# The mixture's expert tiles: 39 of 128 sorted rows instead of 23 of 256

## What was changed

The rows of an expert tile go from 256 to 128, and what is derived from them follows: `SLOTS` from 23 to 39, and `R = ROWS // P`, the number of 128-row blocks in a tile, from 2 to 1. The weight pack of one tile and the depth of the ring stay.

```diff
-ROWS = 256
+ROWS = 128
 SLOTS = TOKENS // ROWS + EXPERTS - 1
```

## The computation

```python
probs = softmax(xt @ gate_w)                       # xt: tokens x 128, 8 experts
gate_val, expert_idx = max(probs), argmax(probs)
oh = one_hot(expert_idx, 8)
he = gelu(einsum('etd,edf->etf', einsum('te,td->etd', oh, xt), W1) + b1)   # f = 512
ye = einsum('etf,efd->etd', he, W2) + b2
moe_out = einsum('te,etd->td', oh, ye) * gate_val
rm = gelu(xt @ rW1 + rb1) @ rW2 + rb2
coef = softmax(xt @ coef_w + coef_b)
return x + moe_out * coef[:, 0:1] + rm * coef[:, 1:2]
```

## The kernel as it stood

| what | value |
|---|---|
| median of the runs | 1741.59 us |
| the profiled execution, its own time | 1741.02 us |
| its span in the profile | 1738.8 us |
| PE busy over the span | 1442.2 us (83%) |
| DVE busy | 1341.9 us (77%) |
| ACT busy | 1136.7 us (65%) |
| POOL busy | 602.2 us (35%) |
| first `go_up` matmul to last `go_down` matmul, first layer of the two | 546.0 to 635 us, roughly |
| the same in the last layer | 1626.0 to 1712.3 us |
| 1645 to 1665 us: PE busy, granted clock, DMA share, GB/s | 20.00 of 20 us, 1.00, 0.70, 227 |

### Profiler output for the unedited kernel

One profiled execution on the slowest core, in us unless ns is written; L12 is line 12 of the kernel. 1 busy time (PEld: TensorE's weight loads), 2 busy tenths in 40 slices (PEclk: granted clock), 3 DMA queues, 4 the chain that ended last, 5 costly groups with the idle time before them and its releaser, 6 DMA issues. The chain is left out here.

```text
span 1738.8 us, 32586 instructions
## 1 busy us (share of the span) xinstructions
PE 1442.2 (83%) x12048; PEld 631.5 (36%) x12048; DVE 1341.9 (77%) x1982; ACT 1136.7 (65%) x1634; POOL 602.2 (35%) x898
## 2 busy tenths in 40 slices
PE   1569999999798966479999999447999999979894
PEld 1312222222766953212222223321222222367793
DVE  6789999997662237899999996789999999665223
ACT  6438898888342424359888986534888988743341
POOL 4442323322134553522232331243323323115454
PEclk9969999999698987869999999686999999969897
DMA  8521222221022751522222211062222221102375
GB/s 229 190 97 45 78 73 74 71 56 23 1 66 94 217 154 38 193 73 60 73 70 70 72 48 22 1 217 72 58 73 73 71 67 53 23 1 74 122 223 161
DMA packets 102456, 151.07 MB, mean 87 GB/s; under 512 B 23471, under 2 KB 71871, under 8 KB 101558
## 3 DMA queue, kind: packets, MB, share of 16 engines
q1 hardware_dynamic: 91178, 139.45, 26.0%
q0 software_dynamic: 11136, 9.72, 1.9%
HBM read 98.41 MB, written 51.26 MB: 86 GB/s over the span
## 5 line engine op out<-in xcount | busy, mean ns | idle before, releaser
L963 DVE TENSOR_REDUCE maxes<-f_att_ring 128x2 f32<-128x1024 f32 x512 | 605.7, 1219 | 27.2 <-PE f_att_ring L846 5.3
L1012 ACT ACTIVATE f_att_probs<-f_att_ring 128x1024 f32<-128x1024 f32 x512 | 518.7, 1025 | 64.0 <-PE f_att_ring L867 56.1
L887 PE MATMUL f_att_ps_o<-f_att_probs,v 128*9 128x256 f32 x4096 | 320.5, 386 | 3.4 <-DVE f_att_inverse L953 3.2
L963 DVE TENSOR_REDUCE maxes<-a_att_ring 128x2 f32<-128x1024 f32 x256 | 302.7, 1219 | 13.3 <-PE a_att_ring L846 2.4
L1012 ACT ACTIVATE a_att_probs<-a_att_ring 128x1024 f32<-128x1024 f32 x256 | 259.3, 1025 | 31.6 <-PE a_att_ring L867 27.7
L846 PE MATMUL f_att_ring<-k_stack,q_stack 48*128 48x512 bf16 x1024 | 207.2, 404 | 63.2 <-PEq L1517 29.2
L867 PE MATMUL f_att_ring<-q_stack,k_stack 51*128 51x512 bf16 x1024 | 203.6, 394 | 1.9 <-DVE maxes L963 1.9
L887 PE MATMUL a_att_ps_o<-a_att_probs,v 128*9 128x256 f32 x2048 | 160.0, 385 | 1.7 <-DVE a_att_inverse L953 1.6
L1332 ACT ACTIVATE f_moe_hidden<-f_moe_psh,f_moe_weights 128x256 f32<-128x256 f32 x184 | 76.7, 470 | 126.8 <-PE f_moe_psh L1279 122.8
L846 PE MATMUL a_att_ring<-k_stack,q_stack 48*128 48x512 bf16 x512 | 103.6, 403 | 36.3 <-PEq L458 19.3
L1489 POOL DMA_INDIRECT done_dram<-f_moe_rows_out,f_moe_row_token x92 | 90.4, 983 | 105.7 <-DVE f_moe_rows_out L1451 91.7
(11 more groups left out here) (198 smaller groups left out, 1908.6 us busy)
## 6 DMA issues: line engine op xcount, KB each, us to landing
f_moe_weights<-in_mlp SPq DMA_DIRECT2D x46, 578.0 KB, 3.8
q_stack<-q_dram SPq DMA_DIRECT2D x96, 96.0 KB
k_stack<-k_dram SPq DMA_DIRECT2D x96, 96.0 KB
v<-v_dram SPq DMA_DIRECT2D x24, 288.0 KB, 5.8
q_dram<-f_proj_part SPq DMA_DIRECT2D x16, 384.0 KB, 2.7
k_dram<-f_proj_part SPq DMA_DIRECT2D x16, 384.0 KB, 2.5
q_stack<-q_dram SPq DMA_DIRECT2D x96, 64.0 KB
k_stack<-k_dram SPq DMA_DIRECT2D x96, 64.0 KB
```

The source lines that it names most:

```text
L887: last = pe.matmul(ps_o[32 * g:32 * g + VW, j % 2, q], v_sb[b % 2][:, kt, 4 * j + g, :], probs[:, (8 * j + 2 * kt + g // 2) % PROBS, g % 2 ...
L963: dve.tensor_reduce(by_pair[:, quarter, :, c], ring_slot("queries", r * UNITS + w), AX.X, ALU.max).then_inc(q_maxed, 1)
L1012: act.activation(probs[:, v % PROBS], ring_slot("keys", b * UNITS + v), ACT.Exp, scale=SCALE).then_inc(exp_done, 1)
```

## Measured

New time over old: 1.0326, so slower.

With 39 tiles of 128 rows the kernel takes 1797.2 us (median of 4 runs, 1796.4 to 1800.6) beside 1741.2 us for the kernel before, measured with it: a ratio of 1.0326, interval 1.0311 to 1.034, so it is 56 us slower. The profiled execution has a span of 1795.5 us (before: 1738.8).

A forecast was written before the change was run, and what follows sets the result against it. The prediction took the ring's latency to bound the expert tiles at 2.8 us each: 39 take 109 us, 23.4 more per layer, less 1.3 at its end. Twice 22 us on 1741.6 gave about 1786 us, 1762 to 1815 in 8 cases of 10.

The forecast's parts named there:

- TensorE's work per tile halves: Expert tiles of both ffn layers: TensorE's time falls from 3.73 us a tile to an estimated 1.87, 73 us for 39 tiles.
- The limit turns into latency loops: Expert tiles: the ring's latency takes over as the limit, in one loop through the weights and one through the store.
- packs' loop: From `move_out` through the weight pack's issue and landing to a later tile's `move_out`: three tiles a turn, 2.6 us a tile.
- Store loop: From `move_out` through the result's store to the copy two tiles on that waits for it: 2.65 us a tile.
- supplement for traffic: Both loops: more bytes per us and waits in two in-order engines lengthen them, so 2.8 us a tile was taken.
- Two loops: Expert tiles: the only latency loops counted were weights at 2.6 us a tile and store at 2.65 us a tile.
- The end of each layer gives back 1.3 us: End of each ffn layer: one scatter less saves 1.3 us.
- The way to the other side: Expert tiles: loads overlap, TensorE paces at 1.9 us, each layer saves about 13 us, 1715 us; chance of faster 0.09.
- the 380 GB/s: Expert tiles: rate needed to move about 710 KB per 128-row tile every 1.87 us.

## Review

### Why the prediction was right, and where a term was too small

Forecast: 1786 us (1762 to 1815), 44 us slower. Measured: 1797.2 us, 56 us slower.

**The main cause.** A tile's transfers (578 KB of weights in, rows in, result out) have latencies that don't shrink with its rows, and the rings of four let only two or three tiles pass in one turn of a loop through such a transfer. A 256-row tile keeps TensorE busy for 3.73 us, which hides them; a 128-row tile for 1.9 us, which doesn't: the loop through the store of a result takes 6.15 us for two tiles. Moving the copy of the token numbers, with its wait for the store, from `move_feat` to `move_out`, and giving weights and rows eight buffers, with the same bytes and the same work, took the kernel from 1797.2 to 1711.3 us and the pace from about 3.05 to 1.95 us a tile. These two edits together ("both edits" below) show the cause. With only 64 of each pack's 578 KB loaded, and nothing else changed, the kernel took 1744.8 us: the packs' traffic lengthens the latencies, but the loops hold TensorE up without it too.

- *TensorE's work per tile halves, to 1.87 us, and no longer paces the tiles.* Right. With both edits TensorE alone made up the chain of waits, at 0.89 + 0.89 + 0.11 us a tile.
- *The limit turns into latency loops, one over the store and one over the packs.* Right, and the store's, the longer one by the forecast's figures too, is the one that bound: from 1679 to 1699 us it stood alone in the chain of waits, at 6.15 us for two tiles. With it opened, by the moved copy alone, the pace was 2.85 us; with eight buffers for the rows too, but four for the packs, it was 2.77 us, by the packs' loop at 8.2 us for three tiles.
- *Store loop 5.3 us for two tiles, packs' loop 2.6 us a tile, and 2.8 us after a supplement for traffic.* This is the term that was too small. The store's loop measured 6.15 us, and the missing 0.85 us is the scatter's landing alone: the forecast kept it at the 3.7 us that it took in the kernel before (1662.46 to 1666.20), and among packs that follow each other more closely it takes 4.6 us, beside 2.6 us with packs cut to 64 KB. The supplement was meant for this, but only at some 0.15 us a tile where 0.43 was needed, and no row of the trace gave that size. The scatter in the kernel before (start, us, engine, instruction):

```profile
1662.46 0.98 POOL L1489 DMA_INDIRECT done_dram<-f_moe_rows_out,f_moe_row_token  x1 [0.30 <-issue]
```

  The packs' loop was within 5% (2.7). Taking 3.05 instead of 2.8 us makes 39 tiles 119 us instead of 109, ten more per layer; the measured stretches were 121.8 and 116.7 us.
- *Two loops.* There are three. The prediction left out the load of rows, of which one turn brings two tiles on and which stands behind a pack in the queue: 1.8 to 3.7 us for 64.5 KB. It is why moving the copy alone, which opens the store's loop, gave back only 12 us: the chain of waits then ran through the load of rows. That it was left out cost the forecast nothing, which is luck: its loop was the shorter one (2.85 us a tile) and the store's hid it.
- *The end of each layer gives back 1.3 us.* The direction was right; all parts outside the tiles gave 5.0 us in the whole run where 2.6 were counted. The tiles took 61.7 us more where 46.8 were counted; 14.9 too little and 2.4 too much make the 12 us between forecast and result.
- *The way to the other side: if loads overlap well, TensorE keeps the pace and the time is 1715 us.* Not so with this change alone, but with both edits: 1711.3 us. Its price was right within 4 us.

The forecast reasoned from the 380 GB/s that TensorE's pace would ask for to a limit elsewhere. That rate was no obstacle: with both edits the DMA engines moved 376 GB/s over 20 us and TensorE kept its pace. The loops alone held it up.

The Trainium skill, in "DMA: Bandwidth & Descriptors", section "Anatomy of one DMA — SWDGE (gpsimd) path", puts most of a small DMA's fixed cost, some 2 us, on the confirmation of the last write, and its section "Latency and other measured facts" has that cost grow with the load on HBM. The traces agree: from its start to its landing the layer's last scatter, with no load beside it, takes 2.1 us (1773.80 to 1775.90), a scatter beside packs of 64 KB 2.6 us, and one beside full packs 4.6 us. Whether the load on HBM does it or that on the DMA engines, these runs don't tell apart. The same page's "Queues, rings and completion order" says that each DMA engine takes a queue's descriptors in ring order; by that, rows wait for the pack ahead of them. The trace agrees: with the moved copy alone, all 52 row loads asked for while a pack was on its way landed after it, 51 of them by 0.2 to 0.6 us, and with packs of 64 KB a row load took 1.8 us.

The kernel before had little room in these loops: `feat` of a tile was ready at 1666.82 us and TensorE began to go up with it at 1667.22, 0.4 us later in a round of 3.73 (kernel before: start, us, engine, instruction):

```profile
1666.28 0.54 DVE L1443 TENSOR_SCALAR f_moe_feat<-f_psl,ln 128x256 f32<-128x256 f32 x1
...
1667.22 1.03 PE L1279 MATMUL f_moe_psh<-f_moe_feat,f_moe_weights 128*128 128x256 f32 x4
```

Halving the round, with loops that hardly shrink, used that room up.

### What to carry to other kernels

Smaller tiles shorten the compute that hides a transfer, not the transfer's latency: before cutting a tile, write down each loop that goes through a DMA (what its landing releases, in the engines' in-order programs, up to the next issue), divide its time by the tiles that one turn brings on, and compare with the new compute time. Do it for every ring, outputs and small loads too, and with landings taken under the heavier traffic. Loops of nearly equal length hide each other: here moving the copy was worth 12 us, the deeper rings 6, both together 86, so an edit that brings little alone isn't yet proof that its wait is harmless; and a tile size is only judged once its rings are deep enough, for the same change was 56 us slower with rings of four and, with both edits, 30 us faster than the kernel before.

### What the runs showed of the hardware

- The DMA engines sustained 376 GB/s over 20 us at a busy share of 1.02, with 578 KB packs read from HBM beside small rows in and out. An estimate by busy share (235 GB/s at 0.76, so 310 at full) was too low by 66 GB/s. The Trainium skill's "HBM Reference", section "Specifications (TRN2)", gives about 358 GB/s as a core's share and says that a core streaming alone gets more; the trace agrees.
- At that rate a pack landed 5.4 to 5.9 us after its issue (median of either layer) instead of 3.9 and cost nothing, since it was asked for seven tiles ahead.
- TensorE's clock fell in the midst of the tiles. In the kernel with eight buffers but the early token copy, a gap of 2.33 us is followed by eight matmuls that take 1.93 instead of 0.89 us:

```profile
1663.40 2.33 issue
1665.73 1.93 PE f_moe_psh L1281 x8
1667.66 1.71 PE f_moe_psy L1294 x8
1669.37 0.12 PE f_psl L1268
1669.49 0.89 PE f_moe_psh L1281 x8
```

  The granted clock was 0.50 from 1665.9 to 1669.2 us, the lower of the two levels, 1.2 instead of 2.4 GHz, and 1.00 on either side; the mean over that layer's tiles was 0.92, beside 0.97 with both edits. In the changed kernel it was 0.50 from 614.9 to 618.2 and from 652.4 to 655.7 us, behind gaps of 1.7 us in TensorE's work; both fall in the first layer, whose tiles had a mean of 0.94 and the slower pace, beside 0.98 in the last, but what share of the difference they make is not shown. Yet a gap of 1.72 us before 1675.45 in the eight-buffer kernel left it at 1.00, as did gaps of up to 1.3 us, at nearly every tile, in the changed kernel from 1680 to 1760 us.
